# An own pass moved between two half units of a two-layer graph attention kernel

## The diff under test

Group 6's own steps become a pass of their own between units 7 and 8, with its own emptying of PSUM (`add_own`); the last pass has group 7 alone, four steps, of which two (`KNOWN`) need only unit 7. `ORDER` and `PLACE` go: no own masks are made ahead of the last rows masks, and none between the operations on the last unit's sums except those of the last two steps. Three copies of the last unit's parts move: two from ScalarE to VectorE, one from ScalarE to GpSimd.

```diff
-OWN_SETS = ((0, 1), (2, 3), (4,), (5,), (6, 7))
-OWN_AFTER = (2, 4, 5, 6)
+OWN_SETS = ((0, 1), (2, 3), (4,), (5,), (6,), (7,))
+OWN_AFTER = (2, 4, 5, 6, 7)
...
-EARLY_OWN = 2
-ORDER = [*range(FINAL - AHEAD), *range(FINAL, FINAL + EARLY_OWN), *range(FINAL - AHEAD, FINAL),
-         *range(FINAL + EARLY_OWN, len(STEPS))]
-PLACE = {t: place for place, t in enumerate(ORDER)}
+KNOWN = HALF // SB
...
 # GpSimd, last unit's minus parts
+            pool.wait_ge(last_minus, 1)
+            pool.tensor_copy(minus_1[:, blocks, 0, :], stage[:, 1, bs, :]).then_inc(last_minus, 1)
             pool.wait_ge(last_minus, 2)
...
 # TensorE
-                if t == FINAL + GROUP_STEPS - 1:
+                if t == FINAL + KNOWN:
                     pe.wait_ge(h_copied, h_before(LAST_UNIT))
                     transpose(LAST_UNIT)
                     project(LAST_UNIT, 1)
...
 # ScalarE
-            for t in ORDER[:FINAL + AHEAD]:
+            for t, (n, kind, g, s) in enumerate(STEPS[:FINAL + KNOWN]):
...
-            for t in range(FINAL + AHEAD, FINAL + AHEAD + HALF // SB):
-                sign(t)
+            copy_first(LAST_UNIT)
...
-            t = FINAL + AHEAD + HALF // SB
+            t = FINAL + KNOWN
             sign(t, range(SB // 2))
             group_exps(LAST_UNIT)
             sign(t, range(SB // 2, SB))
-            act.wait_ge(last_product, 1)
-            nc.scalar.copy(plus[:, :, 0, :], stage[:, 0, bs, :]).then_inc(last_plus, 1)
-            act.wait_ge(last_minus, 1)
-            nc.scalar.copy(minus_1[:, parts_of_unit(LAST_UNIT), 0, :], stage[:, 1, bs, :]).then_inc(last_minus, 1)
-            sign(t + 1, range(SB // 2))
-            act.wait_ge(last_rest, 1)
-            nc.scalar.copy(plus[:, :, 1, :], stage[:, 0, bs, :]).then_inc(last_plus, 1)
-            sign(t + 1, range(SB // 2, SB))
+            sign(t + 1)
...
 # VectorE, behind the loop over the steps
-            for t in range(FINAL, FINAL + EARLY_OWN):
-                make_minus(t)
-                make_plus(t)
-            for t in range(FINAL - AHEAD, FINAL):
+            for t in range(FINAL - AHEAD, FINAL + KNOWN):
                 make_minus(t)
                 make_plus(t)
             u, bs = LAST_UNIT, in_group(LAST_UNIT)
-            make_minus(FINAL + EARLY_OWN)
-            make_plus(FINAL + EARLY_OWN)
             add_parts(u)
             scale(u)
             find_alone(small[:, 5, :], bs)
             mean_if_alone(0, num, small[:, 5, :], bs)
-            make_minus(FINAL + EARLY_OWN + 1)
-            make_plus(FINAL + EARLY_OWN + 1)
             divide(bs)
             residual(u)
             centre(y[:, bs, :], rows_before(u), bs).then_inc(rows_ready, 1)
             dve.wait_ge(rows_ready, u + 1)
-            make_minus(FINAL + AHEAD)
-            make_plus(FINAL + AHEAD)
             dve.wait_ge(squared, 1)
             mean_square(bs)
             inverse_root(*rows_root(bs))
             keep_h(GROUPS - 1, 1)
             exponents_of_unit(u)
-            make_minus(FINAL + AHEAD + 1)
-            make_plus(FINAL + AHEAD + 1)
             multiply_plus(u)
-            t, plus, rest = FINAL + AHEAD + 2, plus_1[:, parts_of_unit(u), :, :], stage[:, 0, bs, :]
-            make_minus(t)
+            t, plus, rest = FINAL + KNOWN, plus_1[:, parts_of_unit(u), :, :], stage[:, 0, bs, :]
+            dve.wait_ge(last_product, 1)
+            nc.vector.tensor_copy(plus[:, :, 0, :], rest).then_inc(last_plus, 1)
             dve.wait_ge(last_plus, 1)
             tt(rest, rest, plus[:, :, 0, :], ALU.subtract).then_inc(last_rest, 1)
+            dve.wait_ge(last_rest, 1)
+            nc.vector.tensor_copy(plus[:, :, 1, :], rest).then_inc(last_plus, 1)
+            make_minus(t)
             make_plus(t)
```

More of the change, by code:

```diff
@@ L580, in step @@
                     if i == 0:
-                        pe.wait_ge(masks_ready, PLACE[t] + 1)
+                        pe.wait_ge(masks_ready, t + 1)
                     first = STEPS[t][3] * wide_by
@@ L776, in _ @@
             nc.scalar.copy(minus_0[:, of_group(0), 0, :], stage[:, 1, :, :]).then_inc(first_high, 1)
-            for t in ORDER[:FINAL + AHEAD]:
-                n, kind, g, s = STEPS[t]
+            for t, (n, kind, g, s) in enumerate(STEPS[:FINAL + KNOWN]):
                 if t > 0:
@@ L797, in _ @@
                         nc.scalar.activation(fac_1[:, 0:2, :], fac_1[:, 0:2, :], ACT.Exp).then_inc(row_exp_out, 1)
-            for t in range(FINAL + AHEAD, FINAL + AHEAD + HALF // SB):
-                sign(t)
-            bs, plus = in_group(LAST_UNIT), plus_1[:, parts_of_unit(LAST_UNIT), :, :]
+            copy_first(LAST_UNIT)
+            bs = in_group(LAST_UNIT)
             act.wait_ge(rows_ready, LAST_UNIT + 1)
@@ L844, in make_minus @@
                     dve.wait_ge(adj_loaded[load % LOADS], 16 * (load // LOADS + 1))
-                dve.wait_ge(sign_ready, PLACE[t] + 1)
+                dve.wait_ge(sign_ready, t + 1)
                 signs = lanes(minus_slot(t))
@@ L853, in make_plus @@
                     dve.wait_ge(masks_used, t - PLUS_SLOTS + 1)
-                dve.wait_ge(minus_made, PLACE[t] + 1)
+                dve.wait_ge(minus_made, t + 1)
                 tt(lanes(plus_slot(t)), adjacency(t), lanes(minus_slot(t)), ALU.bitwise_xor)\
@@ L1107, in _ @@
                     if minus_done < minus_to:
-                        make_minus(ORDER[minus_done])
+                        make_minus(minus_done)
                         minus_done += 1
                     if plus_done < min(plus_to, minus_done):
-                        make_plus(ORDER[plus_done])
+                        make_plus(plus_done)
                         plus_done += 1
@@ L1238, in _ @@
             exponents_of_unit(u)
-            make_minus(FINAL + AHEAD + 1)
-            make_plus(FINAL + AHEAD + 1)
             multiply_plus(u)
-            t, plus, rest = FINAL + AHEAD + 2, plus_1[:, parts_of_unit(u), :, :], stage[:, 0, bs, :]
-            make_minus(t)
+            t, plus, rest = FINAL + KNOWN, plus_1[:, parts_of_unit(u), :, :], stage[:, 0, bs, :]
+            dve.wait_ge(last_product, 1)
+            nc.vector.tensor_copy(plus[:, :, 0, :], rest).then_inc(last_plus, 1)
             dve.wait_ge(last_plus, 1)
             tt(rest, rest, plus[:, :, 0, :], ALU.subtract).then_inc(last_rest, 1)
+            dve.wait_ge(last_rest, 1)
+            nc.vector.tensor_copy(plus[:, :, 1, :], rest).then_inc(last_plus, 1)
+            make_minus(t)
             make_plus(t)
-            dve.wait_ge(last_rest, 1)
             dve.wait_ge(last_plus, 2)
```

## What the kernel has to compute

```python
def _L0_gnn_ref(h, adj, a):
    wh1, wh2 = h @ a[:D], h @ a[D:]
    e = wh1 + wh2.T
    e = jnp.where(e > 0, e, 0.2 * e)
    scores = jnp.where(adj > 0, e, -9e15)
    return jax.nn.relu(jax.nn.softmax(scores, axis=1) @ h)

def _L1_gnn_ref(x, adj, W, a):
    h = x @ W
    e = leaky_relu((h @ a1)[:, None] + (h @ a2)[None, :], 0.01)
    e = jnp.where(adj > 0, e, -1e12)
    return jax.nn.elu(jax.nn.softmax(e, axis=1) @ h)

x = _layernorm(x + _L0_gnn_ref(x, adj, a0))
x = _layernorm(x + _L1_gnn_ref(x, adj, W, a1))
```

## Where the time went without the edit

| what | before |
| --- | --- |
| time, median of 3 runs | 852.32 us (851.84 to 854.45) |
| profiled execution: time, span of the slowest core | 854.84 us, 853.0 us |
| TensorE busy (matmul) | 724.7 us, 85% |
| VectorE busy | 632.3 us, 74% |
| ScalarE busy | 661.0 us, 77% |
| GpSimd busy | 159.1 us, 19% |
| DMA, mean over the span | 83 GB/s |
| spans of the 8 cores | 846.6 to 853.0 us |

### Its profile

One profiled execution on the slowest core, in us unless ns is written; L12 is line 12 of the kernel. 1 busy time (PEld: TensorE's weight loads), 2 busy tenths in 40 slices (PEclk: granted clock), 3 DMA queues, 4 the chain that ended last, 5 costly groups with the idle time before them and its releaser, 6 DMA issues.

```text
span 853.0 us, 21810 instructions; the slowest of 8 cores (846.6 to 853.0 us)
## 1 busy us (share of the span) xinstructions
PE 724.7 (85%) x9383; PEld 696.7 (82%) x9383; DVE 632.3 (74%) x1097; ACT 661.0 (77%) x723; POOL 159.1 (19%) x215
## 2 busy tenths in 40 slices
PE   1379899887877889899979879999999978898993
PEld 0279799886877879899969869899998978897992
DVE  4499988647576577976776377885989458999887
ACT  2487799866767779888868768978998876998962
POOL 3476411002011120110210020110202012021011
PEclk9999999999999999999999999999999999999997
DMA  8989999999999999999999999999999999999700
GB/s 144 86 75 76 88 84 87 88 87 88 87 88 87 86 88 86 88 87 88 85 87 87 88 88 86 87 82 88 89 87 88 88 87 88 82 89 88 67 2 12
DMA packets 20543, 70.99 MB, mean 83 GB/s; under 512 B 3552, under 2 KB 3680, under 8 KB 20320
## 3 DMA queue, kind: packets, MB, share of 16 engines
q0 software_dynamic: 18432, 67.12, 93.6%
q1 hardware_dynamic: 1792, 2.43, 0.9%
q10 hardware_dynamic: 224, 0.07, 0.1%
HBM read 270.66 MB, written 0.26 MB: 318 GB/s over the span
## 4 chain that ended last, share of the span: by engine, by line
DMA 37%; PE 31%; DVE 19%; ACT 7%; issue 5%; SPq 1%; POOL 0%; DVEq 0%; POOLq 0%
DMA adj_sb<-adj_t 34%; PE acc L592 29%; ACT minus_sb L731 7%; DVE plus_sb L855 4%; DVE minus_sb L848 3%; DMA w_t_sb<-w_t 3%; DVE stage L910 2%; DVE sum_part L1141 1%; PE acc L636 1%; DVE plus L1031 1%; DVE stage L913 1%; DVE stage L896 1%; DVE w_pair L1127 1%; DVE stage L909 0%; DVE stage L870 0%
## 5 line engine op out<-in xcount | busy, mean ns | idle before, releaser
L731 ACT ACTIVATE minus_sb<-u_rows,uv 128x1024 int8<-128x1024 f32 (+1 forms) x576 | 562.7, 1045 | 96.6 <-PE acc L592 85.7
L592 PE MATMUL acc<-plus,plus_sb 128*128 128x195 bf16 x4480 | 438.1, 251 | 82.9 <-DVE plus_sb L855 79.1
L592 PEld LDWEIGHTS acc<-plus,plus_sb 128*128 128x128 fp8e4 x4480 | 384.8, 98 | 105.2 <-issue 98.6
L592 PE MATMUL acc<-minus,minus_sb 128*128 128x130 f16 x4544 | 314.1, 222 | 0.0
L592 PEld LDWEIGHTS acc<-minus,minus_sb 128*128 128x128 fp8e4 x4544 | 287.5, 98 | 0.5
L848 DVE TENSOR_TENSOR minus_sb<-minus_sb,adj_sb 128x1024 int16<-128x1024 int16 x224 | 162.7, 729 | 130.8 <-DMA adj_sb<-adj_t 123.8
L855 DVE TENSOR_TENSOR plus_sb<-adj_sb,minus_sb 128x1024 int16<-128x1024 int16 x224 | 158.3, 708 | 21.1 <-PE acc L592 20.7
L408 POOL DMA_DIRECT2D adj_sb<-adj_t x112 | 58.1, 522 | 583.1 <-DVE plus_sb L855 564.7
L731 ACT ACTIVATE minus_sb<-u_rows,other_uv 128x1024 int8<-128x1024 f32 x48 | 51.9, 1141 | 11.8 <-PE acc L592 7.6
L848 DVE TENSOR_TENSOR minus_sb<-minus_sb,own_adj 128x1024 int16<-128x1024 int16 x60 | 47.3, 795 | 4.5 <-ACT minus_sb L731 4.4
L855 DVE TENSOR_TENSOR plus_sb<-own_adj,minus_sb 128x1024 int16<-128x1024 int16 x56 | 39.6, 708 | 9.9 <-PE acc L592 9.8
(11 more groups left out here) (176 smaller groups left out, 394.4 us busy)
## 6 DMA issues: line engine op xcount, KB each, us to landing
adj_sb<-adj_t POOLq DMA_DIRECT2D x112, 512.0 KB, 28.7
own_adj<-adj_t POOLq DMA_DIRECT2D x16, 512.0 KB, 16.5
x_sb<-x_rows SPq DMA_DIRECT2D x1, 1024.0 KB, 15.0
x_sb<-x_rows SPq DMA_DIRECT2D x1, 768.0 KB, 9.2
x_sb<-x_rows SPq DMA_DIRECT2D x1, 256.0 KB, 6.0
out<-stage SPq DMA_DIRECT2D x1, 256.0 KB, 2.9
a_row<-a_row ACTq DMA_DIRECT2D x1, 64.0 KB, 7.6
w_ext<-w SPq DMA_DIRECT2D x2, 16.0 KB, 11.4
```

The source lines that it names most:

```text
L592: ins = nc.tensor.matmul(acc[:, bank + b // per_bank, place:place + cols], masks[:, j, column:column + P], parts[:, first + j, :, :].rearr ...
L731: ins = nc.scalar.activation(rows_view(t, minus_slot(t))[:, j, :], row, ACT.Sign, bias=v)
```

## Measured

The edit cost 1.4% of the run time.

The changed kernel takes 864.29 us (median of 4 runs, 862.87 to 865.75) against 852.11 us for the kernel before in its 4 runs: a ratio of 1.0137, 95% interval 1.0112 to 1.0162. It is slower, by 12.2 us of the medians.

The account below looks back on a forecast made before the run. The prediction took TensorE to set the pace where the change acts: 852.3 + 9.2 (steps) + 1.8 (emptying) + 0.5 (hand-over) - 3.5 (end) = 860.3 us, range 855 to 865.

Parts of the forecast that it names:

- The sum ahead of the end of the rows: Up to the last rows step: 9.2 us of steps, 1.8 us of waiting, 0.5 us of passing over; rows end about 11.5 us later.
- four steps of TensorE: Ahead of the last half unit, where TensorE has no free time: 4 x 2.29 = 9.2 us later for the rows' end.
- the emptying: Ahead of the last half unit's masks: four reductions (3.06 us) and an addition replace some 1.3 us of additions; 1.8 us more waiting.
- a hand-over: Where the half unit passes into the own pass: 0.5 us more.
- the step that named TensorE as the one bound: From 786.25 to the first own step at 817.78: TensorE works almost without a gap and sets the pace.
- The end: Chain behind the rows: three mask pairs go, 4.2 us; moved copies and waits the masks covered take back 0.7; 3.5 us returned.
- this clock: Last steps: TensorE stands idle for several us under the chain; a lower clock could add a little, unsized.
- The rival: Inserted pass swallows the 1.84 us and similar mask waits, chain shortens from 18 to 9 us: about 849 us; faster 0.05.

Follow-up runs that it names:

- the matmuls alone: Changed kernel with group 6's matmuls whole, but no addition, emptying of one feature of 65, signs and masks of 64 columns of 1024: 867.71 us, ratio 1.0112.

## Looking back

### Why the range held and the reason held only in part

**Main cause.** The kernel became slower because group 6's own pass (four steps of layer 1) now stands in series ahead of the last half unit of layer 0, unit 8, where TensorE, VectorE and ScalarE all lack the time for it. The interval from the end of the half unit before it, unit 7, to the end of the rows (of layer 0) grew from 42.7 to 54.3 us. With the pass left out altogether, the interval was 42.5 us and the kernel took 852.96 us, 0.9998 times the kernel before on the same chip. At their old place, behind the rows, the four steps cost nothing that can be measured: they ran under a chain of small VectorE operations, and from the end of the rows to the last matmuls it is 19.65 us with them and 19.2 us in the kernel without the pass.

**The sum ahead of the end of the rows: size right, reason half right.** The prediction held that TensorE alone sets the pace there, and put 9.2 us for four steps of TensorE, 1.8 us for the emptying (the reductions that take the pass's sums out of PSUM) and 0.5 us for a hand-over, 11.5 us; 11.6 us were measured. On the time line of TensorE the sum looks right: 10.4 us from the end of unit 7 to the start of unit 8 (9.2 us of steps and 1.2 us of hand-overs), and a first wait of 2.48 us in place of 1.20. But the step that named TensorE as the one bound failed: with 8 instead of 32 matmuls a step, which frees TensorE some 5 us earlier, only 1.2 us came back (53.1 us). And with whole matmuls and nearly all other work of the pass taken away, 51.7 us were left. So either side holds most of the loss without the other: 10.6 and 9.2 us above the 42.5 us of the kernel without the pass. The total held because TensorE's path is the longer of the two by that 1.2 us, which the prediction did not know: so far it was luck. What the runs took off the interval, one thing after the other down to the kernel without the pass:

| taken off | interval, us | gave back, us |
| --- | --- | --- |
| nothing | 54.3 | |
| the emptying on VectorE | 51.7 | 2.6 |
| the work on signs and masks | 51.7 | 0.0 |
| three quarters of the matmuls | 50.6 | 1.1 |
| ScalarE's order: unit 8's signs ahead of the copies again | 46.9 | 3.7 |
| the pass itself, with its waits for PSUM and its thin steps | 42.5 | 4.4 |

Another order of taking away would give other shares, because the paths run beside one another. The stretch ahead of the end of the rows has no single bound. The prediction read it as TensorE's alone, because TensorE showed almost no gaps; ScalarE is as full there: between 740 and 810 us of the profile before, ScalarE was busy for 66.1 of 70 us, TensorE for 64.6 and VectorE for 63.6. ScalarE's signs of a half unit take 2.46 us a step, more than TensorE's 2.31 us, and it lived on a lead of four steps that the pass used up: in the kernel whose pass has nearly no work, moving the signs of one step of unit 8 back ahead of the copies of unit 7's sums gave back 2.1 us, and all four 3.7 us.

**The emptying** was rightly placed as a cost, at 1.8 us; taking it away gave back 2.6 us.

**The end: the term that was mis-sized.** Four pairs of masks stood in the chain behind the rows; taking three out was to give back 4.2 us, less 0.7 us for two copies moved to VectorE and for waits that the masks had covered: 3.5 us. The three pairs did leave the chain, but from the end of the rows to the start of the last matmuls of the plus masks it is 14.3 us after and 16.3 us before, on every core: 2.0 us were given back. VectorE after, core 2, shows two waits for ScalarE that the masks had covered, and the two copies:

```profile
835.48 0.42 DVE L932 TENSOR_REDUCE small<-stage 128x4 f32<-128x256 f32 x1 [0.55 <-ACT stage L799]
...
839.94 0.17 DVE L1004 TENSOR_SCALAR fac<-fac 128x4 f32<-128x4 f32 x1 [0.73 <-ACT fac L752]
...
840.47 0.59 DVE L1221 CAST plus<-stage 128x260 bf16<-128x260 f32 x1
...
841.70 0.64 DVE L1225 CAST plus<-stage 128x260 bf16<-128x260 f32 x1
```

The waits are 0.55 and 0.73 us, the copies 0.59 and 0.64 us, together 2.5 us where the prediction put 0.7. Then TensorE, no longer covered there, makes its last steps at a lower clock. It waits 3.44 us, runs two small matmuls, waits 3.51 us again, and its last 32 matmuls of the plus masks take 4.37 us on core 2 (up to 5.41 us on others), where the same 32 took 3.51 us before with a wait of 0.42 us among them. That takes back 0.9 to 1.9 us of the 2.0, and in the median of the cores the interval from the end of the rows to the last group of matmuls fell by only 0.8 us, from 19.65 to 18.9 us. The prediction named this clock but left it out of the sum. Windows of TensorE after, core 2 (length, busy time and matmuls, granted clock, DMA share and rate):

```profile
838.00:840.00 2.00, 0.00 (x0) 1.00 0.00 0
840.00:842.00 2.00, 0.44 (x2) 0.59 0.00 0
842.00:844.00 2.00, 0.00 (x0) 0.50 0.00 0
844.00:846.00 2.00, 1.94 (x13) 0.50 0.00 0
846.00:848.00 2.00, 2.00 (x19) 0.71 0.00 0
848.00:850.00 2.00, 2.00 (x36) 1.00 0.00 0
```

The granted clock falls from full (2.4 GHz) to half (1.2 GHz) between 840 and 842 us, behind the first of these waits, is still half when work resumes at 844.06, and is full again from 848 us. The Trainium skill, "TensorE: Matmul & The Clock Gate", Part 1 (the HAM clock gate), says that the clock has a full and a half state and that idleness leads to the half one; by these rows the trace agrees.

**The rival**, that the inserted pass would swallow the waits and the end shrink by half, did not come. The same 1.84 us wait stands in unit 8 after as before: the mask it waits for stands behind a row of small VectorE operations without a gap, in VectorE's own order of work. And the end shrank by 0.8 us.

**The masks made ahead** of the last rows masks were left out of the sum, and rightly: the kernel before without that order alone ran at 1.0001 of its time.

**The loads of the adjacency matrix** are not the cause: on no core of the changed kernel does VectorE wait for one between unit 7 and the end of the rows. In the kernel before it waits for the last one on each core, 0.4 to 2.5 us.

**What stays open.** In the traces the two intervals add up to 10.8 us (11.6 - 0.8), while the medians of the times differ by 12.2 us (interval 9.5 to 13.8 us, by the ratio). The difference is inside the interval; the time is that of the slowest of eight cores, and where the rest arises wasn't tried. How much of the loss the changed kernel would regain with ScalarE's order alone mended, its pass whole, wasn't tried either; the 3.7 us were measured on the pass with nearly no work.

### What to carry to other kernels

Four steps that hid under a latency chain were free here, and in front of the chain's start they put 11.6 us into the kernel, more than the 9.2 us of their matmuls. Before such a move look at all engines of the stretch, and at the lead each has over the next; few gaps on one of them do not make it the only bound. Taking work off one engine tells whether that engine alone holds the kernel; when it gives back little, follow the wait that takes its place, as the 3.96 us for the emptying did here. A chain of waits names inferred releasers: count whether the mask in question needed what the chain names. An engine that runs ahead through a few slots has a lead that an inserted pass spends, and an instruction that must wait for the slow engine (here the copies of the sums) marks the point beyond which no lead can be kept.

### What the runs showed of the hardware

In one profiled execution of the changed kernel the interval from the end of unit 7 to the end of the rows agrees to 0.02 us in seven of the eight cores (54.25 to 54.27 us, 54.73 in the eighth), and to 0.04 us over all eight in the runs without emptying and with the matmuls alone. Yet the last matmuls of the eight cores end 8 to 10 us apart in these three, each counted from its own core's start. In the kernel before, where VectorE waits for loads, the interval spreads from 42.35 to 43.65 us. So where the cores agree this well, differences of half a microsecond between kernels can be read from a trace, while the whole time, whose medians move by us from chip to chip (852.1 to 858.1 us for the kernel before), can't show them.
